# Graph attention over an adjacency matrix: expansion in three groups, the score's bound per node, and a zero row for empty places

### What does this kernel compute?

```python
# x (6144, 512) f32, adj (6144, 6144) int32 with about 8 neighbours a node and the diagonal set
h   = relu(layernorm(x))
hf  = einsum('ni,hif->hnf', h, W)                       # 8 heads of 64
s1, s2 = einsum('hnf,hf->hn', hf, a1), einsum('hnf,hf->hn', hf, a2)
scores = leaky_relu(s1[:, :, None] + s2[:, None, :], 0.2)
att = softmax(where(adj > 0, scores, -9e15), axis=-1)
out = x + elu(concat_heads(einsum('hnm,hmf->hnf', att, hf)))
```

### Which lines change?

- The distance of every place from the middle of a node's edges (ScalarE, absolute value) is gone. VectorE subtracts the node's first edge in f16 and compares the bits of the result, read as unsigned integers, with those of the degree.
- The bound that is subtracted from the scores is computed once per node, between the stages, and travels through the expansion (8 columns more); per edge it is no longer computed.
- The gather buffers are no longer cleared; the table has one more row, of zeros, and places without an edge fetch it.
- The subtraction of 1 in elu moves: the table's values are stored less 1, the exponential has a bias of 1, and VectorE writes the output directly.
- The denominator is inverted without a floor and a test per tile; the inverses are tested once, at the end.
- `expand` goes in three groups of three chunks, through two PSUM banks in turn, and each group is copied by an operation of its own.
- Between the stages the order changes: the maximum, the bound and the split of the values stand ahead of the first expansion.

```diff
-            act.wait_ge(expanded, t + 1)                      # copy_expanded
-            last = nc.scalar.copy(row_of[r % 3][:, 0:full * GROUP, :]..., wide(expand_ps[:, 0:full, 0:GROUP * EXPW]))
+            act.wait_ge(expanded, GROUPS * t + g + 1)
+            nc.scalar.copy(row_of[r % 3][:, g * GROUP:(g + 1) * GROUP, :],
+                           expand_ps[(GROUPS * r + g) % 2]).then_inc(row_of_done, 1)
...
                 if has(-1):                                   # ScalarE, edge_step
-                    copy_expanded(t + 1, r + 1, has(2))
+                    copy_expanded(t + 1, r + 1, 0, has(2))
+                if has(1):
+                    weigh((r - 1) % 3, MULT_DVE)
+                if has(-1):
+                    copy_expanded(t + 1, r + 1, 1, has(2))
+                    copy_expanded(t + 1, r + 1, 2, has(2))
...
-                if has(-4):
-                    distances(t + 4, r + 4, True)
...
-                    nc.scalar.activation(out_sb[:, b, :], res[:, b, :], ACT.Identity, bias=minus1[:]).then_inc(out_done, 1)
...
             def choose(t, r, used):                           # VectorE
-                dve.wait_ge(off_done, t + 1)
+                nc.vector.tensor_scalar(off[:], edge_no[:], first_edge[:, bass.ds(t, 1)], None,
+                                        ALU.subtract).then_inc(step, 1)
+                settle(1)
                 if used:
-                    dve.wait_ge(expanded, t - 1)
-                nc.vector.tensor_scalar(pick[r % 2], off[:, r % 2, :], reach[:, bass.ds(t, 1)], None,
-                                        ALU.is_le).then_inc(pick_done, 1)
+                    dve.wait_ge(expanded, GROUPS * (t - 1))
+                nc.vector.tensor_scalar(pick[r % 2], off[:].bitcast(U16), reach[:, bass.ds(t, 1)], None,
+                                        ALU.is_lt).then_inc(pick_done, 1)
...
-                    nc.vector.tensor_tensor(zmax[:], s1_e, s2_max..., ALU.add)
-                    nc.vector.scalar_tensor_tensor(out=zml[:], in0=zmax[:], scalar=ALPHA, in1=zmax[:], ...)
-                    nc.vector.tensor_tensor(score[:, (r - 1) % 2], zl[:], zml[:], ALU.subtract).then_inc(score_done, 1)
+                    nc.vector.tensor_tensor(score[:, (r - 1) % 2], zl[:], top_e, ALU.subtract).then_inc(score_done, 1)
...
-            for c in range(CHUNKS + 1):                       # TensorE, edge_step
-                if c == MULT_DVE and has(-2):
-                    expand(t + 2, r + 2, True)
+                        if c == 2 and has(-1):
+                            expand(t + 1, r + 1, 2, True)
+                        if c == 5 and has(-2):
+                            expand(t + 2, r + 2, 0, True)
+                        if c == 8 and has(-2):
+                            expand(t + 2, r + 2, 1, True)
...
-                    nc.gpsimd.memset(gath[r % 3], 0.0).then_inc(gath_zeroed, 1)
-                        bounds_check=N - 1, oob_is_err=False)
+                        bounds_check=N, oob_is_err=False)
```

More of the change, by code:

```diff
@@ L12 @@
 I32 = mybir.dt.int32
+U16 = mybir.dt.uint16
 U32 = mybir.dt.uint32
@@ L42, in gat_preln_kernel @@
     ROW = HF + H
-    XW = SLOTS + H + 1
+    XW = SLOTS + 1 + 2 * H
+    S1 = SLOTS + 1
+    TOP = S1 + H
     GROUP = 3
-    BANKS = -(-CHUNKS // GROUP)
+    GROUPS = CHUNKS // GROUP
     EXPW = P + XW
     HALF = HF // 2
-    assert N % (2 * P) == 0 and D % P == 0 and BANKS <= 3 and HF == 512 and QUARTERS * STEPS * WORDS == N and GROUP * EXPW <= 512
-    table = nc.dram_tensor("node_table", [N, ROW], F32, kind="Internal").ap()
+    assert N % (2 * P) == 0 and D % P == 0 and GROUPS * GROUP == CHUNKS and HF == 512 and QUARTERS * STEPS * WORDS == N and GROUP * EXPW <= 512
+    table = nc.dram_tensor("node_table", [N + 1, ROW], F32, kind="Internal").ap()
     w_view = W.rearrange("(s h) (k p) f -> p k s h f", p=P, s=2)
@@ L64, in gat_preln_kernel @@
         h_ps = [psum[:, 4:6, :], psum[:, 6:8, :]]
-        expand_ps = psum[:, 0:BANKS, :]
+        expand_ps = [bank[i][:, 0:GROUP * EXPW].rearrange("p (c w) -> p c w", w=EXPW) for i in range(2)]
         sum_ps = [psum[:, 4:6, :], psum[:, 6:8, :]]
-        prob_ps = bank[3][:, 0:CHUNKS * H].rearrange("p (c h) -> p c h", h=H)
+        prob_ps = bank[2][:, 0:CHUNKS * H].rearrange("p (c h) -> p c h", h=H)
         ident = sb("ident", [P, P], F32)
@@ L163, in gat_preln_kernel @@
         first_edge = sb("first_edge", [P, T], F32)
-        neg_middle = sb("neg_middle", [P, T], F32)
+        degree_h = sb("degree_h", [P, T], F16)
         reach = sb("reach", [P, T], F32)
         part = [sb(f"part{i}", [P, T, XW], BF16) for i in range(2)]
-        part2 = sb("part2", [P, T, H], BF16)
-        resid = sb("resid", [P, T, H], F32)
+        part2 = sb("part2", [P, T, 2 * H], BF16)
+        resid = sb("resid", [P, T, 2 * H], F32)
         ok = sb("ok", [P, 4], F32)
         okays = sb("okays", [P, T], F32)
-        den_ok = sb("den_ok", [P, T, H], F32)
+        rden = sb("rden", [P, T, H], F32)
+        rden_ok = sb("rden_ok", [P, T, H], F32)
         s2_max1 = sb("s2_max1", [H, 1], F32)
@@ L175, in gat_preln_kernel @@
         verdict = sb("verdict", [P, 1], I32)
-        off = sb("off", [P, 2, EDGES], F16)
+        off = sb("off", [P, EDGES], F16)
         match = sb("match", [P, CHUNKS, SLOTS], F32)
@@ L239, in gat_preln_kernel @@
         EARLY = T - UNROLL
-        DEGREE_READY, DIAG_READY = (1, 11), 22
+        prep_count = {}
         def rows(ap, t):
@@ L358, in _ @@
         def _(pool):
+            nc.gpsimd.memset(row_sb[0:1, 0, :], 0.0).then_inc(zeroed, 1)
+            pool.wait_ge(zeroed, 1)
+            pool.dma_start(table[N:N + 1, :], row_sb[0:1, 0, :]).then_inc(zero_stored, 16)
             nc.gpsimd.memset(ones_f[:], 1.0).then_inc(pool_const, 1)
@@ L391, in store_row @@
                     pool.dma_start(rows(table, t - 1), row_sb[:, b, :]).then_inc(row_stored[b], 16)
-                if not has(-3) and has(0):
-                    pool.wait_ge(mask_done, t + 1)
-                    nc.gpsimd.memset(gath[r % 3], 0.0).then_inc(gath_zeroed, 1)
             each_tile(pool, store_row, 1)
-            pool.wait_ge(gath_zeroed, 3)
+            pool.wait_ge(mask_done, T)
             for b in range(3):
@@ L415, in _, with copy_expanded @@
         def _(act):
[L416 to L423, removed]
-                act.wait_ge(expanded, t + 1)
+            def copy_expanded(t, r, g, used):
+                act.wait_ge(expanded, GROUPS * t + g + 1)
                 if used:
                     act.wait_ge(aggregated, t - 2)
[L428 to L435, removed]
+                nc.scalar.copy(row_of[r % 3][:, g * GROUP:(g + 1) * GROUP, :],
+                               expand_ps[(GROUPS * r + g) % 2]).then_inc(row_of_done, 1)
             def node_step(i, r, has):
                 t = UNROLL * i + r
[L439 to L443, removed]
                 if has(0):
@@ L470, in node_step @@
                     to = (r - 1) % 3
+                    if not has(2):
+                        act.wait_ge(zero_stored, 16)
                     if has(4):
@@ L473, in node_step @@
                         act.wait_ge(s2_maxed, t - 3)
-                    nc.scalar.copy(values[:, bass.ds(t - 1, 1), SLOTS + 1:XW], h_ps[b][:, 0:1, HALF:HALF + H])
+                    nc.scalar.copy(values[:, bass.ds(t - 1, 1), S1:TOP], h_ps[b][:, 0:1, HALF:HALF + H])
                     nc.scalar.copy(s2_own[:, bass.ds(t - 1, 1), :], h_ps[b][:, 1:2, HALF:HALF + H])
                     nc.scalar.copy(row_sb[:, to, HF:ROW], h_ps[b][:, 1, HALF:HALF + H])
-                    nc.scalar.copy(row_sb[:, to, 0:HF].rearrange("p (s w) -> p s w", s=2),
-                                   h_ps[b][:, :, 0:HALF]).then_inc(h_copied, 1)
+                    nc.scalar.activation(row_sb[:, to, 0:HF].rearrange("p (s w) -> p s w", s=2),
+                                         h_ps[b][:, :, 0:HALF], ACT.Identity, bias=minus1[:]).then_inc(h_copied, 1)
             act.wait_ge(pool_const, 17)
@@ L483, in _ @@
             each_tile(act, node_step, 1)
[L485 to L488, removed]
+            for g in range(GROUPS):
+                copy_expanded(0, 0, g, False)
             act.wait_ge(own_score_done, 1)
@@ L524, in edge_step @@
                     if has(4):
[L525 to L534, removed]
+                        act.wait_ge(out_done, t - 3)
+                    nc.scalar.activation(exp_att[:, r % 2, :], att[:, r % 2, :], ACT.Exp,
+                                         bias=ones_f[:, 0:1]).then_inc(exp_done, 1)
+            each_tile(act, edge_step, 2)
             def dense_exp(v, t, second, c):
@@ L753, in node_step @@
                     place(0, EARLY, turned_ps[0][:, 0:EARLY])
-                    split(0, UNROLL)
                     dve.wait_ge(words_packed, T)
@@ L847, in _ @@
+            dve.wait_ge(prep_pe, 2)
+            link(nc.vector.tensor_reduce(s2_max1[:], bank[4][0:H, 0:P], AX_X, ALU.max))
```

(64 more changed lines are left out.)

109 lines of the change are left out of this document (38 added, 71 removed).

### What did one profiled run look like?

The page is one execution under the profiler, slowest core; times in us unless marked ns, Lnnn a source line. Parts: engine busy times, 40 slices in busy tenths (PEclk is TensorE's granted clock), DMA queues, the critical chain, the costliest instruction groups (busy, mean ns, idle before and its releaser), DMA issues.

```text
span 1072.4 us, 19158 instructions
## 1 busy us (share of the span) xinstructions
PE 815.4 (76%) x5385; PEld 644.2 (60%) x5385; DVE 819.1 (76%) x2299; ACT 838.6 (78%) x1923; POOL 489.1 (46%) x504
## 2 busy tenths in 40 slices
PE   0677776777677677628989879898889899888884
PEld 0455444444445445426777767787778777777773
DVE  5588888888888888875777677777877787777764
ACT  0988888888888888636888778887879788878873
POOL 1000000000000000547777777777777777777770
PEclk9998889888988988858999999999989989999997
DMA  9899999999999999346788788878887787788871
GB/s 312 342 414 417 415 416 417 417 417 417 416 416 417 417 416 417 151 140 194 231 246 247 237 247 259 244 238 240 254 231 248 242 252 247 242 250 244 244 236 60
DMA packets 95941, 319.18 MB, mean 298 GB/s; under 512 B 18651, under 2 KB 18651, under 8 KB 95904
## 3 DMA queue, kind: packets, MB, share of 16 engines
q1 hardware_dynamic: 57504, 202.92, 49.0%
q0 software_dynamic: 38400, 115.83, 35.8%
HBM read 305.33 MB, written 25.36 MB: 308 GB/s over the span
## 4 chain that ended last, share of the span: by engine, by line
issue 29%; DMA 26%; POOL 23%; DVE 10%; ACT 5%; PE 3%; SPq 1%; POOLq 1%; ACTq 0%; DVEq 0%
POOL adj_sb L409 23%; DMA adj_sb<-in_adj 22%; DMA adj_sb<-node_table,index 3%; DVE adj_sb L780 2%; ACT mask L461 2%; ACT hn L450 1%; PE psum L1065 1%; DMA x_sb<-in_x 1%; PE psum L1067 1%; ACT row_sb L477 1%; DMA a_sb<-in_L_gnn_a 1%; ACT hn_t L466 1%; POOLq L409 1%; DVE hn L573 1%; DVE w_sb L577 1%
## 5 line engine op out<-in xcount | busy, mean ns | idle before, releaser
L409 POOL DMA_INDIRECT adj_sb<-node_table,index x432 | 444.8, 1030 | 144.6 <-issue 132.3
L1065 PE MATMUL psum<-adj_sb,mask 128*128 128x256 f32 x864 | 276.8, 403 | 73.3 <-DVE adj_sb L780 73.2
L461 ACT ACTIVATE mask<-adj_sb 128x6144 bf16<-128x6144 int32 x48 | 255.6, 5325 | 59.0 <-DMA adj_sb<-in_adj 58.9
L495 ACT ACTIVATE adj_sb<-adj_sb 128x64 f32<-128x64 f32 x1152 | 285.2, 336 | 1.6
L1067 PE MATMUL psum<-adj_sb,mask 128*128 128x264 f32 x864 | 273.8, 400 | 0.0
L1065 PEld LDWEIGHTS psum<-adj_sb,mask 128*128 128x128 f32 x864 | 165.1, 199 | 113.9 <-DVE adj_sb L780 60.8
L993 PE MATMUL psum<-w_sb,hn_t 128*128 128x264 f32 x768 | 218.1, 445 | 0.0
L391 POOL DMA_DIRECT2D node_table<-row_sb x48 | 26.2, 546 | 410.8 <-ACT row_sb L477 410.8
L780 DVE TENSOR_TENSOR adj_sb<-adj_sb,psum 128x1024 f32<-128x1024 f32 x144 | 192.8, 1394 | 16.1 <-ACT psum L507 16.1
L993 PEld LDWEIGHTS psum<-w_sb,hn_t 128*128 128x128 f32 x768 | 166.3, 223 | 59.7 <-issue 25.1
L1067 PEld LDWEIGHTS psum<-adj_sb,mask 128*128 128x128 f32 x864 | 171.6, 199 | 25.5
(11 more groups left out here) (149 smaller groups left out, 1293.3 us busy)
## 6 DMA issues: line engine op xcount, KB each, us to landing
adj_sb<-in_adj SPq DMA_DIRECT2D x48, 3072.0 KB, 18.3
x_sb<-in_x SPq DMA_DIRECT2D x96, 256.0 KB, 10.6
node_table<-row_sb POOLq DMA_DIRECT2D x48, 260.0 KB, 6.1
adj_sb<-node_table SPq DMA_DIRECT2D x48, 256.0 KB, 4.3
out<-out_sb SPq DMA_DIRECT2D x48, 256.0 KB, 3.7
adj_sb<-node_table,index POOLq DMA_INDIRECT x432
w_sb<-in_L_gnn_W SPq DMA_DIRECT2D x8, 128.0 KB, 3.5
a_sb<-in_L_gnn_a SPq DMA_DIRECT2D x2, 256.0 KB, 6.5
```

What stands on the lines that cost most here:

```text
L409: nc.gpsimd.indirect_dma_start(gath[r % 3][:, c, :], None, table, bass.IndirectOffsetOnAxis(index[:, r % 2, c:c + 1], 0), bounds_check=N - ...
L461: nc.scalar.activation(mask[:, r % 2, :], adj_sb[:, r % 3, :], ACT.Relu, accum_out=adj_sum[:, bass.ds(t, 1)]).then_inc(mask_done, 1)
L495: last = nc.scalar.mul(piece, piece, gath[b][:, c, HF + head:HF + head + 1])
L1065: nc.tensor.matmul(to[:, 0, 0:HALF], one_hot, gath[b][:, c, 0:HALF], start=(c == 0), stop=(c == OWN))
```

### How long did it take before?

| | |
|---|---|
| median of 3 runs | 1071.3 us (1070.1 to 1075.57) |
| profiled execution, its own time | 1074.05 us |
| its span | 1072.4 us |
| PE / PEld busy | 815.4 / 644.2 us |
| DVE / ACT busy | 819.1 / 838.6 us |
| POOL busy | 489.1 us, 46% of the span |
| mean granted TensorE clock | 0.915 |
| moved by DMA | 319.18 MB, mean 298 GB/s |
| chain that ended last | issue 29%, DMA 26%, POOL 23%, DVE 10%, ACT 5%, PE 3% |
| GB/s in the node stage, in the edge stage | about 415; about 245 |
| busy from 480 to 1060 us: DVE, ACT, POOL | 428.95, 466.73, 434.97 us |

### What happened to the run time?

New time over old: 1.022, so slower.

The changed kernel takes 1097.55 us in the median of 4 runs (1085.97 to 1100.41); the kernel before takes 1071.12 us beside it. The ratio is 1.022, with a 95% interval of 1.014 to 1.030: slower, by 1.4 to 3.0%. The profiled execution was the fastest of the four (1085.97 us, span 1084.2 us).

What follows compares the result with a forecast made beforehand. The prediction took GpSimd's gathers to bound the kernel from 480 us on, so only the stage change and the end would move: 1071.3 + 2 - 3 - 1.5, about 1068.5 us, range 1061 to 1077.

Steps and rivals of the forecast that it cites:

- GpSimd bounds the kernel from 480 us on: Steady stretch: gathers of 1028 ns follow each other after 0.30 us, nine making about 11.95 us a tile, 574 us for 48.
- The index has 0.3 us to spare at most: Before a tile's first gather: its index is written just in time; the change should widen this slack by 0.5 to 1 us.
- three things counted on: Work leaving ScalarE, the bound's arithmetic leaving VectorE, and earlier expansion in groups should widen the index's slack, 0.5 to 1 us.
- The steady stretch moves by about 0: Gathers from 480 us on: more slack for the index shortens no gather, so about 0 us.
- The rival: Empty places' zero-row reads land 2 us later, costing 1 us a tile, 48 us, 1117 us; slower by over 0.5%: 0.19.
- Change of stage: Before the first gather: about 6 us off without the clearing, 8 us added for the first expansion's bound; net about +2 us.
- The hole ahead of the second tile's gathers: GpSimd's gap of 3.41 us before the second tile's gathers should close to 0.30 us, -3 us.
- Tail: Behind the last gather: the bias pass of 0.72 us and some short operations leave, -1.5 us.
- Interference: VectorE and GpSimd side by side could move gathers either way by 0.01 us each, 4 us.

Runs made afterwards that it cites:

- slower execution: The changed kernel as it is, run once more against the kernel before: 1098.22 us against 1072.09; its profiled execution took 1098.15 us.

### Why was the prediction wrong?

The prediction was 1068.5 us, range 1061 to 1077, with no change in the steady stretch; the kernel took 1097.55 us.

**The main cause.** GpSimd gathers nearly without pause, and each tile's index must be there when the gathers of the tile ahead end. Before, the index was 2.63 us early in the median and never less than 0.74; this is its *slack*. The change spent it down to 1.0 us (0.75 in a slower execution), and in 9 to 14 of 48 tiles the index came too late, each time costing GpSimd 0.6 to 2.8 us. These waits are 6.0 of the 11.6 us by which the stretch of the gathers grew in the faster execution, and 15.9 of 21.1 in the slower one; the rest are longer gathers. Three parts of the change spend from the one slack:

1. Empty places fetch the zero row, and a tile's gathers land 3.30 us behind the end of its last gather instruction instead of 2.24 (the *lag*). About half of that is the one address: with 128 zero rows at addresses of their own the lag was 2.76 us and the kernel took 1080.6 us. (The few real edges of the ninth chunk then fetch another row than their own; bytes and operations are the same.)
2. The third group is expanded behind the first sums of the tile in hand. Where TensorE has idled for a late landing and runs at the low clock (granted 0.50 to 0.63), the index waits for those sums as well: its path, from the landing of one tile to the index of the next but one, grows from about 8 to between 8.4 and 9.2 us. In the kernel before, nine tiles were at the low clock too, and their path stayed at 7.3 to 7.7 us. With one expansion of nine chunks again the path was at most 8.2 us in such tiles, and the kernel took 1084.8 us.
3. The two-step choice (the subtraction and the comparison that give `pick`) stands ahead of the next index on VectorE. With the distances on ScalarE again, and so one comparison on VectorE, the path was 7.94 us in the median where it had been 8.31, and the kernel took 1091.1 us, beside 1098.2.

Two runs speak for the slack as the common cause, and not three costs side by side. Putting VectorE's index work ahead of the choice for a later tile removes nothing and gave 1082.9 us, though only its slowest execution was traced, which still had 8.8 us of waits. Undoing the shared address and the grouping together brought the gathers' stretch back to 578.8 us (before: 579.3), with no gap but one of 0.5 us, and 1077.1 us; each alone had already given back more than half of the loss (1.007 and 1.009 times the kernel before, against 1.022), and the two together gave 1.005.

Point by point:

- *GpSimd bounds the kernel from 480 us on, at about 11.95 us a tile.* Right for the kernel before, where no tile from the third on waited for its index. Not in 9 to 14 tiles of the changed kernel.
- *The index has 0.3 us to spare at most, and the slack will widen by 0.5 to 1 us.* **This is the step that failed.** The slack was misread, and its change had the wrong sign. The index at 708.68 us was set against the gather at 709.30, which the timeline marks as released by it. That was the ninth gather of the tile ahead. The first gather that this index served started at 710.61 (timeline of the kernel before):

```profile
710.61 0.99 POOL L409 DMA_INDIRECT adj_sb<-node_table,index  x1 [0.30 <-issue]
```

  So even this tile, a poor one, had 1.34 us, and the median tile 2.63. None of the three things counted on widened it. ScalarE's freed time could not: the index path ran through VectorE, where the choice grew from one operation of 0.54 us to two of 0.53 us with a pause between, of 0.3 us in most tiles: 0.8 us more, while the two removed operations of the bound, 0.23 us each and partly overlapped, gave back 0.3 us. And the expansion in groups lengthened the path at the low clock.
- *The steady stretch moves by about 0.* Wrong by 11.6 us in one execution and 21.1 in the other: 6.0 and 15.9 us of waits for the index, the rest longer gathers. Summed over the 432 gathers, what each takes above 0.99 us was 17.3 us before, and 22.8 and 22.5 us after.
- *The rival: one shared address lands reads later, the index loop outruns its slack, 1117 us.* The mechanism was named and was at work. It was sized at 2 us of lag for every tile and at a slack of 1 us; the lag grew by 1.06 us, and only tiles with a long lag or a slow TensorE ran out.
- *Change of stage, about +2 us, as -6 for the clearing and +8 for the new work.* Measured +1.90, but both terms were too large, and that they cancelled is luck: with only the clearing gone and the zero row in, the kernel before had its first gather 4.9 us earlier, which leaves 6.8 us for the new work.
- *The hole ahead of the second tile's gathers closes, -3 us.* It closed, from 3.41 to 0.30 us, but the third tile's first gather then waited 1.46 and 1.50 us, where it had waited 0.30.
- *Tail, -1.5 us.* Measured -1.7 us in one execution and +0.7 in the other. The -1.7 is not shown to be the removed pass: in the kernel before and in the slower execution TensorE was at the low clock for 7 us of the tail (granted 0.52 and 0.53), in the faster one at the full clock in the same part. Between the two alike tails nothing was gained.
- *Interference moves gathers by 0.01 us each either way, 4 us.* The size was about right, +5.5 us; the cause was not settled. 1.0 us of it is the very first gather, which took 2.09 us instead of 1.08 in every kernel with the new order between the stages. It isn't the zero row: with that alone added to the kernel before the sum was 18.2 us. With the distances back on ScalarE it was 20.9 us, and with 128 zero rows and one expansion 19.3 us, so it seems to depend on which VectorE operations fall beside a gather; no run shows this by itself.

The terms of the sum as given make 1068.8 us, not 1068.5; nothing hangs on it.

What stays open: how the three parts share the loss (their gains overlap, so no share is well defined), and why the shared address costs what it does. The long lag and the low clock of a bad tile were seen in order only: TensorE idles while the landing is late, then runs slow. No run held the clock up while the landing was late.

### What carries over to other kernels?

When one engine runs back to back, measure for every input of its next turn how early it comes, over all turns and with its spread, before calling work on the other engines free; a change that frees one engine while it lengthens that path can turn a busy resource into a waiting one. Check which instruction really needs the signal: the releaser that a row names is the last semaphore event, and here that was not the one that mattered. Keep work that can run slow, as TensorE's sums did behind an idle stretch, off the path of such an input. Several small delays that spend from one slack don't add: the zero row alone, which also saves the clearing, left the time as it was (1074.2 us against 1074.6), and undoing either its shared address or the grouping gave back more than half of the loss.

### What did the runs show of the hardware?

- Rows whose index was out of bounds were not moved: GpSimd's queue, which carries the table's stores too, moved 115.83 MB instead of 127.83. GpSimd's instruction took as long: 1.00 us in the median for a tile's ninth chunk, with or without them.
- Some 120 reads a tile of one HBM row of 2,080 bytes landed later than as many reads of different rows. From the end of the last gather instruction to the operation that waits for the landing it was 3.30 against 2.76 us in the median, and with one expansion in place of three 3.34 against 2.77.
- TensorE ran at the granted clock of 0.50 after idle stretches of 3.7 and 4.16 us, and two of its sums took 1.06 to 1.22 us in place of 0.6.
- From the end of the index's write to the start of the gather that waited for it were about 0.9 us (728.07 to 728.98 us).
- A gather beside VectorE's element-wise operations on two SBUF inputs (the residual and the output) took up to 1.52 us, 1.09 us in the mean of 80 in the kernel before; beside the long multiplication with one input in PSUM it took 1.00 us. The Trainium skill, "GPSIMD Engine Reference", Specifications, names such VectorE instructions with two SBUF inputs as contending with GpSimd; the trace agrees. Over the 432 gathers the excess was 17.3 us in the kernel before.
- While GpSimd cleared a gather buffer (4.45 us), a VectorE operation took 2.90 us and ended with the clearing; with the zero row put into the kernel before and the clearing gone, the same operation took 0.19 us.
